# A recurrence's fourth step ahead of a router's gate: tanh before exponential, transposition before index search

**Profile.** One profiled execution on the slowest core, in us unless ns is written; L12 is line 12 of the kernel. 1 busy time (PEld: TensorE's weight loads), 2 busy tenths in 40 slices (PEclk: granted clock), 3 DMA queues, 4 the chain that ended last, 5 costly groups with the idle time before them and its releaser, 6 DMA issues.

```text
span 3789.3 us, 224561 instructions
## 1 busy us (share of the span) xinstructions
PE 3617.0 (95%) x88978; PEld 3037.5 (80%) x88978; DVE 2458.5 (65%) x10716; ACT 1460.8 (39%) x5317; POOL 1362.4 (36%) x3151
## 2 busy tenths in 40 slices
PE   6789999999999999999999999999999999988987
PEld 5678888888888888888888888888888885444444
DVE  8777777777777777777777777777777772111111
ACT  8633333333333333333333333333333332333332
POOL 6424444444444444444444444444444441000000
PEclk8899999999999999999999999999999999999999
DMA  5200000000000000000000000000000001121112
GB/s 172 54 8 12 11 12 11 11 11 11 11 12 11 11 11 11 12 11 11 11 11 11 12 11 11 11 11 11 12 11 11 11 8 37 53 75 53 53 51 61
DMA packets 219010, 90.06 MB, mean 24 GB/s; under 512 B 139952, under 2 KB 205904, under 8 KB 218704
## 3 DMA queue, kind: packets, MB, share of 16 engines
q1 hardware_dynamic: 218832, 87.28, 8.9%
HBM read 53.70 MB, written 33.55 MB: 23 GB/s over the span
## 4 chain that ended last, share of the span: by engine, by line
PE 52%; DVE 14%; issue 13%; POOL 12%; ACT 5%; POOLq 2%; DVEq 1%; ACTq 1%; DMA 0%; SPq 0%
PE bank L877 13%; PE bank L954 6%; PE bank L865 6%; PE bank L1034 6%; PE bank L947 5%; PE bank L1018 5%; PE bank L898 3%; ACT Y L574 3%; POOL CI L423 2%; DVE ACC L688 2%; POOL R L472 2%; POOL R L453 2%; PE bank L1042 2%; PE bank L922 1%; PE bank L931 1%
## 5 line engine op out<-in xcount | busy, mean ns | idle before, releaser
L877 PE MATMUL bank<-WHH,H 128*32 128x128 f32 x32768 | 1097.9, 275 | 34.4 <-DVE H L656 34.3
L877 PEld LDWEIGHTS bank<-WHH,H 128*32 128x32 f32 x32768 | 857.0, 110 | 137.2 <-DVE H L656 88.1
L865 PE MATMUL bank<-WIH,INP 128*32 128x128 f32 x16384 | 635.8, 273 | 1.5 <-DVE INP L705 1.5
L688 DVE SCALAR_TENSOR_TENSOR ACC<-bank,GR,ACC 128x128 f32<-128x128 f32 x1792 | 512.8, 332 | 0.8 <-ACT ACC L528 0.3
L865 PEld LDWEIGHTS bank<-WIH,INP 128*32 128x32 f32 x16384 | 468.9, 110 | 1.9 <-DVE INP L705 1.8
L1034 PEld LDWEIGHTS bank<-Y,VT 128*32 128x32 f32 x8192 | 162.3, 108 | 318.5 <-ACT Y L574 309.3
L545 ACT ACTIVATE EX<-MX 128x1 f32<-128x1 f32 x256 | 75.4, 295 | 832.7 <-DVE MX L737 832.7
L521 ACT ACTIVATE HTOK<-bank 128x128 f32<-128x128 f32 x1024 | 279.4, 273 | 260.6 <-PE bank L877 258.9
L787 DVE TENSOR_SCALAR bank<-INP,SH 128x512 f32<-128x512 f32 x66 | 49.6, 753 | 505.8 <-ACT Y L574 505.8
L574 ACT ACTIVATE Y<-bank 128x32 f32<-128x32 f32 x1024 | 202.6, 198 | 416.9 <-PE bank L1034 416.9
L1042 PE MATMUL bank<-INP 128*32 128x512 bf16 (+1 forms) x4096 | 350.4, 344 | 3.0 <-issue 3.0
(11 more groups left out here) (157 smaller groups left out, 7184.4 us busy)
## 6 DMA issues: line engine op xcount, KB each, us to landing
CI<-in_x SPq DMA_DIRECT2D x64, 256.0 KB, 2.6
XR<-in_x SPq DMA_DIRECT2D x32, 512.0 KB, 4.7
lt_rows<-LC SPq DMA_DIRECT2D x256, 64.0 KB, 1.6
XR<-lt_rows SPq DMA_DIRECT2D x32, 512.0 KB, 4.0
out<-X SPq DMA_DIRECT2D x8, 2048.0 KB, 10.0
WHH<-in_w_hhT SPq DMA_DIRECT2D x1, 1024.0 KB
X<-in_conv_w SPq DMA_DIRECT2D x1, 576.0 KB
WIH<-in_w_ihT SPq DMA_DIRECT2D x1, 512.0 KB
```

The costliest lines, as they stand in the source:

```text
L688: ins = nc.vector.scalar_tensor_tensor(acc[:, :], src, GR[:, e:e + 1], acc[:, :], ALU.mult, ALU.add)
L865: mm(pre[B * j:B * j + B, 0:128].rearrange("p (k i) -> p k i", k=KH), INP[:, par, k, t * B:(t + 1) * B], of_group(WIH[:, k, :], j), start= ...
L877: last = mm(bPRE[t % 2][B * j:B * j + B, 0:128].rearrange("p (k i) -> p k i", k=KH), H[:, ph, k, pt, :], of_group(WHH[:, k, :], j), start= ...
```

**Starting point.**

| | us |
|---|---|
| median of 3 runs | 3791.55 (3790.15 to 3794.19) |
| profiled execution, its own time | 3791.35 |
| its span in the trace | 3789.3 |
| PE busy | 3617.0 (95%) |
| PEld busy | 3037.5 (80%) |
| DVE busy | 2458.5 (65%) |
| ACT busy | 1460.8 (39%) |
| POOL busy | 1362.4 (36%) |

**Reference program.**

```
# layer 0: a recurrence over the 1024 pixels, then a mixture of 8 experts per pixel
inp  = tanhshrink(batchnorm(ln_c(x)) @ w_in.T + b_in)          # 256 wide
h_t  = tanh(inp_t @ w_ih.T + b + h_{t-1} @ w_hh.T)             # 512 wide, 1024 steps, batch 32
x    = x + h @ w_out.T + b_out
t    = ln_t(tokens(x));  p = softmax(t @ router_w + router_b)
t    = tokens(x) + sum over the two largest p (renormalized) of p_e * (t @ expert_w[e] + expert_b[e])
# layer 1: a recurrence over the 32 rows (9-tap convolution, ReLU), then one over 1024 pixels
row_r = relu(conv9(ln_c(x)_r + row_{r-1}) + bias);  x = x + row
y_t   = sigmoid(batchnorm(ln_t(x) @ W.T)_t + y_{t-1} @ V.T);  out = x + y
```

**Change tried.** On ScalarE, step(3) (tanh and bias copy of the fourth step) moves from behind the exponential to ahead of its wait. On VectorE, state(3) moves from behind the denominator DN to between the maximum and the index search. In slots without the moe stage both stay where they were. Nothing else differs, and the number of instructions on every engine is the same.

```diff
@@ scalar, slot @@
                 if "moe" in on:
+                    step(3)
                     act.wait_ge(mx_ready, o + 1)
                     nc.scalar.activation(EX[:, :], MX[:, 0:1], ACT.Exp, scale=-1.0, bias=MX[:, 1:2]).then_inc(e_ready, 1)
-                step(3)
+                else:
+                    step(3)
@@ vector, slot @@
                     nc.vector.max(MX[:, :], LG[:, :]).then_inc(mx_ready, 1)
+                    state(3)
                     wait_first(dve, mx_ready, o + 1, dve_waits)
                     nc.vector.max_index(IX[:, :], MX[:, :], LG[:, :]).then_inc(gate, 1)
                     dve.wait_ge(gate, 5 * o + 1)
                     dve.wait_ge(e_ready, o + 1)
                     nc.vector.tensor_copy(IXF[:, :], IX[:, :])
                     nc.vector.tensor_scalar(DN[:, :], EX[:, :], 1.0, None, ALU.add).then_inc(gate, 1)
-                state(3)
-                if "moe" in on:
                     dve.wait_ge(gate, 5 * o + 2)
...
                     dve.wait_ge(gr_ready, o + 1)
+                else:
+                    state(3)
```

**After the run.** The edit hardly moved the run time (-0.35%).

| | before | after |
|---|---|---|
| median | 3794.24 us (6 runs, 3790.15 to 3797.48) | 3779.97 us (6 runs, 3777.97 to 3785.54) |
| span of the profiled execution | 3789.3 us | 3775.8 us |

The ratio is 0.9965 (95% interval 0.9953 to 0.9977): the changed kernel is faster by 0.35%. Its time lies 7.5 us above the predicted one, inside the range of 3760 to 3787 us and 1 us above the narrower one of the forecast itself (3767 to 3779). Part of the 7.5 is the kernel before, whose six runs have a median 2.7 us above the three that the forecast started from. The gain itself is 14.3 us between the medians and 13.5 us between the spans, where 18.6 us were forecast.

What follows compares the result with a forecast made beforehand. The bound was a ring through TensorE, ScalarE, GpSimd and VectorE, turning once per pair of slots. 13.3 us from the ring plus 5.3 early made 18.6 us off 3791.35: 3772.5 us, range 3767 to 3779, eight in ten 3760 to 3787.

Steps and rivals of the forecast that it cites:

- the ring: Even slot's step 2, slot end, ScalarE copy, GpSimd, LTOK, odd slot's maximum, VectorE to step 1's transposition; turns 121 times.
- is thus held twice: TensorE in the even slot waits for VectorE's row at step 0, 0.24 us, and again at step 2.
- VectorE's row: VectorE's work from the maximum through reciprocal, state(0) and TC to step 1's transposition, claimed to come 0.11 us earlier.
- this return: Of the 0.24 us wait removed at the even slot's step 0, some 0.13 comes back at step 2.
- 0.11 us a turn: VectorE's reciprocal and everything behind it start 0.11 us earlier, shortening the ring: 121 x 0.11 = 13.3 us.
- 5.3 us early: Before the convolution starts, H's transposition is on the path in early slots: 8 x 0.66 = 5.3 us gained.
- the eight slots with the long wait: Early slots where TensorE waits 1.72 and 2.10 us for H at the start; each forecast 0.66 us shorter.
- the 0.66 us: Early slots: transposition's end moves from 1.06 to 0.40 us behind the maximum; TC's excess idling of 0.85 covers it.
- A: Even slot's TensorE wait held the kernel: 121 x 0.24 = 29.0 us plus early 5.3 go, 3757 us; chance 0.14.
- B: Order on VectorE does not matter; the ring keeps its length, only early slots gain: 3786 us; chance 0.13.
- C: Slower: index search not under the transposition, reciprocal keeps its 0.31 us; 29.0 us lost less 5.3, 3815 us; chance 0.07.

Runs made afterwards that it cites:

- experiment 2: Changed kernel with state(3) moved one place later, behind the index search instead of ahead of it; 3787.27 us, ratio 0.9974 to the kernel before.
- experiment 3: Changed kernel with the denominator ahead of the cast of the indices on VectorE; 3766.43 us, ratio 0.9919 to the kernel before.
- experiment 6: Kernel before with only VectorE's part: state(3) behind the maximum, tanh still behind the exponential; 3852.71 us, ratio 1.0159.
- Experiments 4: Changed kernel with GpSimd's gather for the next slot moved behind R3 in odd slots; 3761.94 us, ratio 0.9905 to the kernel before.
- experiment 7: Kernel before with only GpSimd's gather moved behind R3 in odd slots; 3777.64 us, ratio 0.9962.
- experiment 5: Changed kernel with both the denominator ahead of the cast and GpSimd's gather behind R3 in odd slots; 3756.75 us, ratio 0.9907 to the kernel before.
- experiment 1: Kernel before with only ScalarE's part: tanh of step 3 ahead of the exponential, VectorE as before; 3795.98 us, ratio 0.9999.

**Why the prediction came out as it did.**

**What bounds the kernel: the ring, as forecast, but one hold of TensorE where the prediction saw two.** Held against the end of the reciprocal (its start and duration, from the rows above and the earlier trace rows), the pair follows it in all four orders tried:

| | reciprocal ends behind the maximum | pair |
|---|---|---|
| changed kernel, against before | 1.03 against 1.11: -0.08 us | -0.080 us |
| experiment 2, against 1 | 1.08 against 1.11: -0.03 | -0.035 |
| experiment 3, against 1 | 0.90 against 1.11: -0.21 | -0.196 |
| experiment 6, against before | 1.58 against 1.11: +0.47 | +0.465 |

Experiments 4 and 7 show the other half of the ring, on GpSimd. TensorE's side of it is told best by the starts of its matmuls in an even slot, from TensorE's last transposition (T3C) to step 0 and from z's product to step 2 (us between starts, one slot each, near 1600 us):

| | to step 0 | to step 2 | pair, above experiment 5's |
|---|---|---|---|
| before | 0.44 | 0.44 | 0.26 |
| changed kernel | 0.20 | 0.59 | 0.18 |
| experiment 2 | 0.20 | 0.64 | 0.24 |
| experiment 7 | 0.29 | 0.44 | 0.11 |
| experiment 5 | 0.21 | 0.43 | 0 |

What the first two columns have above experiment 5's adds up to the third within 0.04 us. The kernel before thus lost 0.23 us at step 0 and nothing at step 2: that TensorE "is thus held twice" was wrong. The second limit was only just reached. From step 0 to step 2 TensorE's loads are 4.39 us apart (1608.26 and 1612.65), and the ends of the two transpositions that they need 4.40 (1608.20 and 1612.60). When the hold at step 0 went, step 2 therefore took back all but what the end of VectorE's row gained: 0.15 us, where 0.13 were forecast. The forecast of this return was right, though the row that it rested on can't tell a hold from a limit just reached, and in that it had some luck.

**The term that failed: 0.11 us a turn.** The steps on the way were right to 0.02 us: transposition 0.10 (forecast 0.09), index search 0.34 (0.33), denominator 0.68 (0.70), reciprocal 0.87 (0.88). But the term is the shift of "everything behind" the reciprocal, and it was taken from the starts alone. The groups by line, VectorE, 290 to 3090 us, of the changed kernel and then of experiment 7, whose gate is as before (busy us, mean ns of one | idle before):

```profile
L748 DVE RECIPROCAL G<-DN 128x1 f32<-128x1 f32 x243 | 39.9, 164 | 8.3
```

```profile
L751 DVE RECIPROCAL G<-DN 128x1 f32<-128x1 f32 x243 | 29.3, 121 | 0.0
```

The reciprocal became 43 ns longer, in every slot. Of the 0.12 us by which it starts earlier, 0.08 are left: 9.7 us instead of 13.3. The warning stood in the row that gave the new distance: the last slot's reciprocal takes 0.16 us, the one behind the transposition 0.12. I took the distance from the first and kept the duration of the second.

**The second term: 5.3 us early.** The mechanism is there: of the eight slots with the long wait, five got 0.66 to 0.67 us shorter, as forecast. Two gained 0.40 and 0.45, and the last one lost 0.46, as told above. The slot ahead of the eight gained 0.29. (The forecast's own range counted 3 to 8 us for this term, above its bounds of 0.9 and 5.3.) In one of the two, an even slot, the order of time of after shows what is late next:

```profile
198.80 0.31 DVE L658 STREAM_TRANSPOSE H<-HTOK 128x128 f32<-128x128 f32 x1 [0.37 <-issue]
199.17 0.81 PEld L880 LDWEIGHTS bank<-WHH,H 128*32 128x32 f32 x32 [0.52 <-DVE H L658]
```

At step 1 of that slot TensorE waits for state(0), which VectorE starts after the loop's turn. I had tested the 0.66 us against the idle time of TC alone, not against state(0) ahead of it. Together the ring's 3.6 us, the early slots' 1.3 and the 2.7 of the kernel before's median make up the 7.5 us by which the time missed the forecast, to 0.1 us.

**The rivals.** A (3757 us) asked for a step 2 without a wait; its load waits 0.24 us. Experiment 2 separates the wait at step 0 from the time: the wait is gone, and the pair is only 0.035 us shorter. Experiment 7 doesn't, as there both fell together; it shows that GpSimd's row sets that wait as well. One of my arguments against A was weaker than I put it: that step 2's load starts 0.05 us behind its transposition shows only that the load is next in line. In experiment 5 the transposition runs from 1592.82 for 0.29 us and the load starts at 1593.16, as close as ever, and the matmuls lose nothing. The distance between the matmuls' starts tells more.

B (3786 us) asked for a reciprocal still 0.99 us behind the maximum; it starts at 0.87, and experiment 3 gains 0.196 us a pair against experiment 1 from order. "VectorE: DVE Perf Modes" in the Trainium skill, section "The DRAIN you can't avoid", has a semaphore after each of eight copies cost nothing extra, and adds that a next operation that is not held starts earlier. Rival B follows from the first half alone. These runs differ from the first half for instructions of 0.1 to 0.2 us: with as many operations, the row from maximum to reciprocal took 0.90 to 1.11 us by order alone, and the measurement decides. They agree with the second: behind the denominator the transposition started 0.08 us before the denominator's end, the reciprocal that waits for it 0.04 us after it (changed kernel, 1599.37 and 1599.41).

C (3815 us) asked for an index search later than 0.45 us; it started at 0.34. Experiment 6 shows C's kind of loss, by another cause.

**What to carry to other kernels.**

A wait in the list is worth what its ring is worth: look for the wait that comes back when this one goes, and follow the work around until it closes. Here a GpSimd copy nowhere near the largest wait gave as much as the change made for that wait. On VectorE it paid here to put an independent instruction between a short one and the next that needs its result: exchanging two rows took another 0.097 us off each pair of slots (23.085 to 22.988 us). To see whether TensorE is held, compare the starts of its matmuls with those in a kernel in which nothing holds them. When a row from another place in the trace lends a distance, take its duration as well.

**What the runs showed of the hardware that was not expected.**

The reciprocal on 128 x 1 elements took 121 ns in the kernels in which it directly follows the transposition (before, experiments 1 and 7) and 164 ns in all others, behind the denominator as well as behind the cast. Whether the profile counts time into it there that otherwise overlaps with the transposition was not tried; the pair times say that the 43 ns are real for what follows.

The idle 0.17 us ahead of step 0 is the same whether H was ready 0.48 us before the load (changed kernel, 1598.95 and 1599.43) or 0.12 (experiment 2, 1604.66 and 1604.78); the trace names nobody in the first case and VectorE in the second. A releaser on a gap that keeps its length is only the last event ahead of it.
